# A four-layer mixture-of-experts kernel: input in six loads, weight splits on VectorE, two GpSimd additions at another place

**Trace summary.** One profiled execution on the slowest core, in us unless ns is written; L12 is line 12 of the kernel. 1 busy time (PEld: TensorE's weight loads), 2 busy tenths in 40 slices (PEclk: granted clock), 3 DMA queues, 4 the chain that ended last, 5 costly groups with the idle time before them and its releaser, 6 DMA issues. The chain is left out here.

```text
span 1385.1 us, 18985 instructions
## 1 busy us (share of the span) xinstructions
PE 1202.6 (87%) x6034; PEld 928.1 (67%) x6034; DVE 979.5 (71%) x1885; ACT 628.3 (45%) x1136; POOL 326.5 (24%) x282
## 2 busy tenths in 40 slices
PE   0989999999999999878369889999974999999995
PEld 0656767676767576646137778888873787788873
DVE  6778696969696777443595965555544689999885
ACT  2124444343525344433174445555552566665552
POOL 3120413232131403030304343333312111111000
PEclk9999999999999999968658999999997999999997
DMA  4321222121212020200203201111015122222100
GB/s 134 122 62 61 61 77 61 55 82 46 79 59 76 22 70 17 76 16 0 88 0 123 92 31 61 62 61 58 4 24 136 51 57 76 79 83 83 35 16 31
DMA packets 55592, 84.08 MB, mean 61 GB/s; under 512 B 13004, under 2 KB 45788, under 8 KB 51188
## 3 DMA queue, kind: packets, MB, share of 16 engines
q1 hardware_dynamic: 48608, 75.12, 17.2%
q10 hardware_dynamic: 6932, 8.30, 1.8%
HBM read 74.75 MB, written 8.65 MB: 60 GB/s over the span
## 5 line engine op out<-in xcount | busy, mean ns | idle before, releaser
L1462 DVE TENSOR_TENSOR hid_lo<-hid,hid_hi 128x512 fp32r<-128x512 f32 x128 | 94.4, 742 | 99.1 <-ACT hid_hi L1373 98.8
L1372 ACT ACTIVATE hid<-bank 128x512 f32<-128x512 f32 x128 | 76.5, 597 | 129.7 <-PE bank L1298 129.7
L1315 PE MATMUL bank<-w2hi,hid_hi 128*128 128x256 f32 x512 | 130.0, 286 | 4.3 <-ACT hid_hi L1373 4.3
L1957 PE MATMUL bank<-hc_part,taps 128*128 128x512 f32 x504 | 132.5, 407 | 0.0
L1315 PE MATMUL bank<-w2lo,hid_hi 128*128 128x256 f32 x512 | 128.5, 284 | 0.0
L413 ACT ACTIVATE hid<-bank 128x512 f32<-128x512 f32 x64 | 38.2, 596 | 189.8 <-PE bank L747 186.6
L747 PE MATMUL bank<-hg_part,wproj 128*128 128x512 f32 x384 | 114.5, 433 | 8.2 <-DVE hg_part L586 4.3
L1957 PEld LDWEIGHTS bank<-hc_part,taps 128*128 128x128 f32 x504 | 93.6, 191 | 23.3 <-issue 3.2
L1315 PEld LDWEIGHTS bank<-w2hi,hid_hi 128*128 128x128 f32 x512 | 98.0, 191 | 15.3 <-ACT hid_hi L1373 7.6
L747 PE MATMUL bank<-du_part,wfc 128*128 128x512 f32 x384 | 105.8, 417 | 0.3 <-DVE mean_r L603 0.3
L747 PE MATMUL bank<-xa_part,w 128*128 128x512 f32 x384 | 100.9, 402 | 4.5 <-DVE xa_part L723 4.2
(11 more groups left out here) (262 smaller groups left out, 2661.5 us busy)
## 6 DMA issues: line engine op xcount, KB each, us to landing
w1raw<-in_L_ffn_w SPq DMA_DIRECT2D x8, 1024.0 KB, 5.8
w2raw<-in_L_ffn_w SPq DMA_DIRECT2D x8, 1024.0 KB, 4.7
w1e<-in_L_ffn_w SPq DMA_DIRECT2D x8, 1024.0 KB, 4.9
w2e<-in_L_ffn_w SPq DMA_DIRECT2D x8, 1024.0 KB, 4.8
places_b<-places SPq DMA_DIRECT2D x32, 256.0 KB, 4.7
xc<-in_xp SPq DMA_DIRECT2D x32, 129.0 KB, 2.2
xu<-in_xp SPq DMA_DIRECT2D x32, 128.0 KB, 2.3
xd<-in_xp SPq DMA_DIRECT2D x32, 128.0 KB, 2.2
```

The source lines that it names most:

```text
L1315: nc.tensor.matmul(sums_of(place, i), hid_hi[:, g % 2, i * P:(i + 1) * P], wpart[:, c, :], start=c == 0 and i % 2 == 0 and wpart is w2hi, ...
L1372: nc.scalar.activation(hid[:, g % 2, :], bank[g % 2][:], ACT.Gelu_apprx_tanh)
L1462: nc.vector.tensor_tensor(hid_lo[:, g % 2, :], hid[:, g % 2, :], hid_hi[:, g % 2, :].bitcast(F32), ALU.subtract).then_inc(lo_ready, 1)
L1957: return nc.tensor.matmul(out, lhsT, rhs, start=start, stop=stop)
```

**Starting point.**

| | before |
|---|---|
| time, median of 3 runs | 1390.16 us (1388.4 to 1391.16) |
| the profiled execution's own time | 1386.95 us |
| its span | 1385.1 us |
| TensorE (PE) busy | 1202.6 us, 87% |
| VectorE (DVE) busy | 979.5 us, 71% |
| ScalarE (ACT) busy | 628.3 us, 45% |
| GpSimd (POOL) busy | 326.5 us, 24% |
| mean granted TensorE clock | 0.938 of full speed |

**Reference program.**

```python
# layer 0: reaction and diffusion, then 8 experts gated by the two largest logits
du = zX * lap_x(x) + zY * lap_y(x) + zR * x * (1 - x)
logits = du @ w_gate.T
gates = scatter(softmax(top2(logits)))
x = x + sum_e gates[:, e] * (gelu(du @ w_fc[e].T) @ w_proj[e].T)
# layer 1: one linear map per sequence, layer norm, attention map, one expert, next map
y = x @ W[subject].T + b[subject]
xa = layernorm(y) @ attn_w.T + attn_b + y
x = x + gelu((gelu(xa @ w1 + b1) @ w2 + b2) @ next_w.T + next_b)
# layer 2's scores and layer 3 follow
```

**Modification.** SyncE loads the input of a pair with `z` and six loads over both sequences, in place of twelve loads and `z`. ScalarE issues the loads of the gate weights and of `w_fc` ahead of the other constants. VectorE makes the lower parts of layer 0's two weights, one ahead of its setup and one behind the first gating. GpSimd makes those of `attn_w` and `next_w` within its first iteration. GpSimd's two additions for the next pair follow right on the gating's power. TensorE's small product for `bgate` and its waits stand at later places, and `sel24f` lies in another buffer.

```diff
 # SyncE
             def load_x(n):
                 if not is_first(n):
                     sp.wait_ge(yres_ready, n)
-                for q in range(Q):
-                    for k in range(KD):
-                        for dst, d0, t0, tn in ((xc, 1, 0, S + 2), (xu, 0, 1, S), (xd, 2, 1, S)):
-                            sp.dma_start(dst[:, k, q, :], ...
+                xp = t["xp"].rearrange("d (q n) s -> d q n s", q=Q)
                 sp.dma_start(z[:, :, :].rearrange("p a q -> p (a q)"),
                              t["cond"][bass.ds(n, 1), :].to_broadcast([P, 3 * Q])).then_inc(x_in, 16)
+                for dst, d0, t0, tn in ((xu, 0, 1, S), (xd, 2, 1, S), (xc, 1, 0, S + 2)):
+                    for k in range(KD):
+                        sp.dma_start(dst[:, k, :, :], ...
 # GpSimd
-            for i, (raw, parts) in enumerate(split_weights):
-                pool.wait_ge(ws_hi, i + 1)
-                nc.gpsimd.tensor_tensor(parts[:, 1, :], raw[:], parts[:, 0, :].bitcast(F32), ALU.subtract).then_inc(ws_lo, 1)
+            def split_late():
+                for i, (raw, parts) in enumerate(split_weights[2:]):
+                    pool.wait_ge(ws_hi, i + 3)
+                    nc.gpsimd.tensor_tensor(parts[:, 1, :], raw[:], parts[:, 0, :].bitcast(F32), ALU.subtract).then_inc(ws_late, 1)
             def body(l, j, n):
                 if n is not None:
                     pool.wait_ge(dm_ready, n + 1)
                     nc.gpsimd.tensor_tensor(small[:, 1, :], euler[:, 0:TILES], small[:, 0, :], ALU.pow).then_inc(ex_ready, 1)
+                    if not is_last(n):
+                        pool.wait_ge(x_in, X_IN * n + 2 * X_IN)
+                        nc.gpsimd.tensor_tensor(xu[:], xu[:], xd[:], ALU.add).then_inc(sums, 1)
+                        nc.gpsimd.tensor_tensor(tsum[:], xc[:, :, :, 0:S], xc[:, :, :, 2:S + 2], ALU.add).then_inc(sums, 1)
                 if j is not None:
                     ...
+                if is_first(n):
+                    split_late()
                 ...
                 if j is not None:
                     pool.wait_ge(var_ready, j + 1)
                     nc.gpsimd.tensor_tensor(rstd[:], var[:], neghalf[:], ALU.pow).then_inc(rstd_ready, 1)
-                if n is not None and not is_last(n):
-
-                    pool.wait_ge(x_in, X_IN * n + 2 * X_IN)
-                    nc.gpsimd.tensor_tensor(xu[:], xu[:], xd[:], ALU.add).then_inc(sums, 1)
-                    nc.gpsimd.tensor_tensor(tsum[:], xc[:, :, :, 0:S], xc[:, :, :, 2:S + 2], ALU.add).then_inc(sums, 1)
 # ScalarE
+            act.dma_start(wgate[:], t["L0_ffn_w_gate"]).then_inc(wgate_in, 16)
+            act.dma_start(w1raw[:], t["L0_ffn_w_fc"].rearrange("p k n -> p (k n)")).then_inc(ws_in[0], 16)
             for dst, src in consts:
                 act.dma_start(dst[:], src).then_inc(consts_in, 16)
-            act.dma_start(w1raw[:], t["L0_ffn_w_fc"].rearrange("p k n -> p (k n)")).then_inc(ws_in[0], 16)
 # VectorE
+            def split_early(i):
+                raw, parts = split_weights[i]
+                dve.wait_ge(ws_hi, i + 1)
+                nc.vector.tensor_tensor(parts[:, 1, :], raw[:], parts[:, 0, :].bitcast(F32), ALU.subtract).then_inc(ws_lo, 1)
                 if is_first(n):
                     for piece in range(HC):
                         reaction(n, piece)
+                    split_early(0)
                     setup()
                 if n is not None:
                     gating(n)
+                if is_first(n):
+                    split_early(1)
 # TensorE, first iteration
-            pe.wait_ge(consts_in, 16 * len(consts))
-            (the product for bgate)
                     m.then_inc(lg_done, 1)
                     if is_first(n):
-                        pe.wait_ge(setup_v, 6)
-                        pe.wait_ge(setup_p, 1)
-                        pe.wait_ge(ws_lo, 2)
+                        pe.wait_ge(consts_in, 16 * len(consts))
+                        (the product for bgate)
+                        pe.wait_ge(ws_lo, 1)
                     pe.wait_ge(du_ready, PARTS * n + 3)
                     hidden0(n, 0)
                     hidden0(n, 1)
                 ...
+                if is_first(n):
+                    pe.wait_ge(setup_v, 6)
+                    pe.wait_ge(setup_p, 1)
+                    pe.wait_ge(ws_lo, 2)
                 if n is not None:
                     pe.wait_ge(gp_ready, n + 1)
```

More of the change, by code:

```diff
@@ L150, in layers_0_and_1 @@
         hid0 = sb("hid0", [P, 2, N])
-        sel24f = hid0[0:3 * E, :, :].rearrange("p a n -> p (a n)")
         hg_part = sb("hg_part", [P, 2, 2, N], F32R)
@@ L175, in layers_0_and_1 @@
         x2tok = sb("x2tok", [P, TILES * D])
+        sel24f = x2tok[0:3 * E, :]
         carrier = sb("carrier", [P, 1])
         consts_in = sem("consts_in")
+        wgate_in = sem("wgate_in")
+        ws_late = sem("ws_late")
         idx_in = sem("idx_in")
@@ L251, in layers_0_and_1 @@
         consts = [(ident, t["ident"]), (ones, t["ones"]), (keep["iota64"], t["iota64"]), (sel24f, t["sel24"]),
-                  (iota8, t["iota8"]), (wgate, t["L0_ffn_w_gate"]), (attn_raw, t["L1_ffn_attn_w"].rearrange("p k n -> p (k n)")), (next_raw, t["L1_ffn_next_w"].rearrange("p k n -> p (k n)")),
+                  (iota8, t["iota8"]), (attn_raw, t["L1_ffn_attn_w"].rearrange("p k n -> p (k n)")), (next_raw, t["L1_ffn_next_w"].rearrange("p k n -> p (k n)")),
                   (vecs, t["L1_vecs"]), (lora_a, t["lora_a"]), (lora_bt, t["lora_bt"]), (gate2, t["L2_ffn_gate_w"]),
@@ L257, in layers_0_and_1 @@
         split_weights = [(w1raw, wfc), (w2raw, wproj), (attn_raw, attn_w), (next_raw, next_w)]
-        X_IN = 16 * (3 * KD * Q + 1)
+        X_IN = 16 * (3 * KD + 1)
         LOS = 3 * KD
@@ L274, in _ @@
         def _(sp):
-            sp.dma_start(idx[:], t["itok_B_0_7"].rearrange("(o n) -> o n", o=1)).then_inc(idx_in, 16)
             def load_x(n):
@@ L279, in load_x @@
                     sp.wait_ge(yres_ready, n)
-                for q in range(Q):
-                    for k in range(KD):
-                        for dst, d0, t0, tn in ((xc, 1, 0, S + 2), (xu, 0, 1, S), (xd, 2, 1, S)):
-                            sp.dma_start(dst[:, k, q, :],
-                                         t["xp"][k * P + d0:k * P + d0 + P, bass.ds(n + NP * q, 1), t0:t0 + tn]
-                                         .rearrange("p o n -> p (o n)")).then_inc(x_in, 16)
+                xp = t["xp"].rearrange("d (q n) s -> d q n s", q=Q)
                 sp.dma_start(z[:, :, :].rearrange("p a q -> p (a q)"),
                              t["cond"][bass.ds(n, 1), :].to_broadcast([P, 3 * Q])).then_inc(x_in, 16)
+                for dst, d0, t0, tn in ((xu, 0, 1, S), (xd, 2, 1, S), (xc, 1, 0, S + 2)):
+                    for k in range(KD):
+                        sp.dma_start(dst[:, k, :, :],
+                                     xp[k * P + d0:k * P + d0 + P, :, bass.ds(n, 1), t0:t0 + tn]
+                                     .rearrange("p q o n -> p q (o n)")).then_inc(x_in, 16)
             def load_subjects(j):
@@ L324, in body @@
                     load_x(n)
+                    sp.dma_start(idx[:], t["itok_B_0_7"].rearrange("(o n) -> o n", o=1)).then_inc(idx_in, 16)
                     sp.wait_ge(idx_in, 16)
@@ L747, in mm @@
                 return nc.tensor.matmul(out, lhsT, rhs, start=start, stop=stop)
-            pe.wait_ge(consts_in, 16 * len(consts))
-            for k in range(KD):
-                m = mm(bank[2][0:R, 0:E], lora_bt[:, k, :], gate2[:, k, :], k == 0, k == KD - 1)
-            m.then_inc(bgate_done, 1)
             def split_products(out, factors):
@@ L800, in body @@
                 if n is not None:
+                    if is_first(n):
+                        pe.wait_ge(wgate_in, 16)
                     pe.wait_ge(du_ready, PARTS * n + 1)
@@ L807, in body @@
                     if is_first(n):
-                        pe.wait_ge(setup_v, 6)
-                        pe.wait_ge(setup_p, 1)
-                        pe.wait_ge(ws_lo, 2)
+                        pe.wait_ge(consts_in, 16 * len(consts))
+                        for k in range(KD):
+                            m = mm(bank[2][0:R, 0:E], lora_bt[:, k, :], gate2[:, k, :], k == 0, k == KD - 1)
+                        m.then_inc(bgate_done, 1)
+                        pe.wait_ge(ws_lo, 1)
                     pe.wait_ge(du_ready, PARTS * n + 3)
@@ L891, in body @@
                     if is_first(j):
-                        pe.wait_ge(ws_lo, len(split_weights))
+                        pe.wait_ge(ws_late, 2)
                     if l is not None:
```

**After the run.** Run time went up by 0.56%.

The changed kernel took 1396.92 us (median of 5 runs, 1394.64 to 1398.88) against 1388.40 us of the kernel before in the same series (5 runs, 1387.67 to 1391.16): a ratio of 1.0056, 95% interval 1.0037 to 1.0074. It is slower by some 8 us. The profiled execution took 1394.95 us, its span is 1393.1 us against 1385.1.

A forecast was written before the change was run, and what follows sets the result against it. TensorE was taken to set the pace, stopping where VectorE chains, stretched by GpSimd, feed it. Beginning -3.5, diagonal -6, x2 delay +10.5, second pair +1 sum to +2 us: 1392 us, range 1383 to 1399.

The forecast's parts named there:

- the side: Whole kernel: slower by over 0.2%, chance 0.38; faster by over 0.2% had 0.33, within 0.2% had 0.29.
- A VectorE step waits until the running GpSimd addition ends, one step for each GpSimd instruction: VectorE chains under GpSimd additions and subtractions: one step passes per GpSimd instruction; the diagonal took 2.88 us under a 2.40 us addition.
- The beginning gains 3.5 us: Beginning, without GpSimd's weight splits in the reaction: first gated product, at 43.87 us before, comes 2 to 7 us earlier, 3.5 taken.
- the hold-up that the forecast had named as possible: Beginning, first gating: up to four GpSimd instructions (two additions, two late splits) hold up gating and the second split.
- The additions delay x2 by 3.9 us, of which 1.85 are free: 2.1 us lost in each of five iterations: Gating tail and x2 additions: two GpSimd additions of about 2.4 us let two steps pass; 10.5 us lost in all.
- The iteration of pair 1: Iteration of the second pair: the delay of x2 is hidden up to 1 us, counted as +1 us.
- The forecast's way to the other side: Next input lands behind the first gating, beginning keeps its 7 us, x2's delay is half as long: about 1383 us.
- TensorE gains 1.0 us at the diagonal: Full iterations: with the additions gone from the diagonal, TensorE gains about 1.0 us in each of six, 6 us in all.
- The forecast's reason: Behind the diagonal: the gain stays about 1.0 us, as the next gated product waits for a ScalarE result anyway.
- The clock: TensorE's granted clock: the prediction named no change of it and gave it no term in the sum.

**Why the prediction was right on the side and short on the size.**

The forecast was 1392 us, 2 us over before, in a range of 1383 to 1399; measured were 1396.92 us, 8.5 over. The range held and the side was right, the size was not. The side had been given a chance of 0.38, against 0.33 for the other. In the two profiles, which lie 8.0 us apart, the change gained 0.9 us up to the logits of pair 2 (pairs count from 0) where the forecast has 3.5; the five full iterations of pairs 2 to 6 lost 6.0 us where it has 5.5; and the last 3.0 us lie in code that is the same in both.

The main cause: GpSimd's two additions, put behind the gating's power, hold up VectorE's gating and the x2 additions; TensorE then idles 2.2 to 2.4 us ahead of the low-rank product in each of five iterations, and behind four of these five waits its granted clock is low (0.52 to 0.55 over that product, which takes 3.4 to 3.6 us instead of 1.9). With the additions alone put back the kernel took 1390.36 us, 1.0002 of before (0.9983 to 1.0021), where the full change stood at 1.0056. With thirteen unused products that fill TensorE's gaps the changed kernel took 1386.73 us, 0.9969 of before, although x2 came as late; the same kernel with the additions back and the one gap left there filled took 1387.09 us, 0.9961. So at full clock the new place costs nothing that these runs can measure: what TensorE loses ahead of x2 it gets back at the diagonal, and the loss is the clock.

Point by point, as forecast and as found:

- *A VectorE step waits until the running GpSimd addition ends, one step for each GpSimd instruction.* Right for the steps on which the forecast rests, and put too widely: a step over 4 columns took 2.41 us beside an addition of 2.40 us, but a reciprocal beside the second addition took its usual 0.18 us. Four GpSimd powers of together 3.95 us in the same place, with the additions at their old one, delayed no step, and that kernel took 1387.34 us, 0.9974 of before. In the Trainium skill, "SBUF — State Buffer", section "Who interferes with whom", VectorE and GpSimd share one pair of ports that belongs to one of them for a whole instruction; by that rule the trace agrees for additions and subtractions, but the powers, which read the same memory, show no such hold here, and there the measurement decides. The powers had 4 columns and the additions 1024, so whether the kind or the size frees them stays open.
- *The beginning gains 3.5 us.* This term was mis-sized: 0.5 us, read at pair 1's logits (74.31 to 73.83 us), and at the forecast's own mark, the first gated product, there was no gain but a loss of 1.3 us (43.87 to 45.20 us) where it had 2 to 7 us gained. The reaction lost its stretches as forecast, and du came 8 us earlier instead of 10, since the first input was complete only at 14.7 us against 12.3. Then four GpSimd instructions, two additions and two late splits, took four gating steps along for 6.6 us, the hold-up that the forecast had named as possible, at its full length.
- *The additions delay x2 by 3.9 us, of which 1.85 are free: 2.1 us lost in each of five iterations.* Nearly right: 2.5 us, from 10.8 to about 13.3 us between logits and low-rank product. In the iteration of pair 4 x2 came 4.3 us later: 3.7 us beside the two additions, and 1.0 us beside GpSimd's subtractions for y, into which the late x2 additions ran, less 0.3 us of slack. The iteration of pair 1, where the forecast let 1 us of gain and 1 us of delay cancel, became 0.45 us shorter. The forecast's way to the other side was summed wrongly: a delay of x2 half as long, 1.95 us, leaves 0.1 us in each iteration beyond the free 1.85, which gives about 1378 us and not 1383. It did not come about, as the input landed within the first gating.
- *TensorE gains 1.0 us at the diagonal.* Too small: 1.0 us up to the diagonal's product and 1.6 us behind it, where the casts of the gated parts are no longer held up; 2.6 us in each iteration, as much as the wait for x2 takes. The forecast's reason, that the next gated product waits for a ScalarE result anyway, did not hold: in the iteration of pair 4 before the change that result was there at 317.3 us, and the product began at 321.49, right behind the held-up diagonal.
- *The clock* had no term in the sum, and this is the step that failed. The stretch from the low-rank product to the diagonal's product took 18.2 us in one of the five iterations after the change and 19.75 to 21.92 in four, at a granted clock of 0.77 to 0.92: 10.8 us above five times 18.16. Before, low clocks cost 4.4 us over the five iterations. The rise of 6.4 us is the five iterations' rise of 6.0 (370.98 to 376.95 us) within half a microsecond. That the forecast's own five iterations, 10.5 lost and 5 gained, come to 5.5 us is luck, two errors that cancel: a gain taken too small, and a clock left out.

The Trainium skill, "TensorE: Matmul & The Clock Gate", section "What's actually happening", has the gate follow how busy TensorE has been of late; the trace agrees, with the low-rank product at 3.4 to 3.6 us behind four of the five waits and at 1.9 us where products filled them.

Not settled: seven unused products, about 1.9 us, ahead of the wait for x2 brought the changed kernel's time to 1.0004 of before (0.9981 to 1.0027), but in the profiled execution the clock stayed low in four of the five iterations. Why the clock falls behind one wait and not behind another of the same length stays open too. And the profile's last 3 us of the slowdown lie in code that is the same; that stretch took 868.4 to 875.0 us in the profiles of the six experimental kernels.

**What to carry to other kernels.**

Before a GpSimd addition is moved, look at what VectorE does in the new place: a chain of small steps was a bad neighbour here, as four steps of 0.18 us took 6.6 us beside four GpSimd instructions in the first iteration. Then ask where TensorE waits because of it, and what it runs at behind the wait: here a wait of 2.5 us took the place of waits and delays of 2.6 us, and yet five iterations became 6.0 us longer, since the clock fell behind the new one. A control with the gaps filled by unused products told the clock's share from the wait's.

**What the runs showed that was not expected.**

- Filling gaps paid by itself: four unused products of together 1.2 us ahead of one wait, with the additions at their old place, made the kernel 0.39% faster than before (interval 0.18 to 0.59%); the granted clock between the low-rank product and the diagonal's product, low at 0.91 in three of five iterations without the four products, was 1.00 in all five.
- The clock fell without any wait for x2 too: before the change it was 0.84 to 0.91 in the stretch from the low-rank product to the diagonal's product in three of five iterations, where TensorE's longest single wait was 1.1 us.
- A wait of 2.4 us was not always followed by the low clock: after the change, in the iteration of pair 5, the low-rank product behind 2.37 us of waiting took 1.94 us.
- GpSimd's second addition lasted 2.34 us at its old place, where it began while VectorE's held-up diagonal was still running (320.98 us, the diagonal until 321.56), and 1.89 us in its new place.
